# Four transformer blocks on one core: a new static order for the main part, a scan with other matmuls between its steps, and a last attention with masked keys

## What was changed

It has three parts. In the main part the scheduler's durations are written anew, and it picks the next task by its earliest start plus a small offset for the sequence (`AGE`) and for the kind of task (`NUDGES`, drawn from 17 seeds). In the scan the loop is unrolled, and each step's matmul is followed on TensorE by one matmul more: for 64 steps a fourth of the last part's keys and values of one sequence, for the other steps one of 208 columns whose result is not used. VectorE takes the keys out of PSUM twice, each time times a mask on the partitions, and the values once. In the last part the keys, the values and the spreading of queries are therefore gone; a unit is now four heads, whose scores are four matmuls with 32 rows of contraction and 256 columns, in two row groups; the maxima are taken over four heads at once, the turned input is copied by VectorE and no longer by ScalarE, and three sequences are in flight.

```diff
-HOP, NEAR, SWITCH = 0.15, 0.2, 1.3
+HOP, DRAIN, SWITCH = 0.05, 0.15, 1.3
+AGE = 0.2
+NUDGES = (1966, 18445, 10849, 79328, 24187, 63472, 81082, 92253, 3503, 96880, 66341, 29442, 16408, 2079, 89334, 93030, 84360)
...
+def nudged(kinds, seeds):
+    back = dict.fromkeys(sorted(kinds), 0.0)
+    for seed in seeds:
+        x = (seed * 7919 + 12345) % 2147483647
+        few, wide = (0.02, 0.06, 0.2)[seed % 3], (0.2, 0.6, 2.0)[seed // 3 % 3]
+        for k in back:
+            x = x * 48271 % 2147483647
+            y = x * 48271 % 2147483647
+            if x < few * 2147483647:
+                back[k] += (y / 2147483647 - 0.5) * wide
+            x = y
+    return back
...
-            first = min(start for start, _ in starts.values())
-            t = min((t for t in starts if starts[t][0] <= first + NEAR), key=lambda t: (t[4], at[t]))
+            t = min(starts, key=lambda t: (starts[t][0] + back[t], at[t]))
...
-                e = work.add("vector", "maxima", a, (u, i), p, 1.4 if a.self_attn else 1.65, s)
-                e = work.add("scalar", "exps", a, (u, i), p, 3.1 if a.self_attn else 0.75, e)
-                e = work.add("vector", "probs", a, (u, i), p, 2.0 if a.self_attn else 1.25, e)
+                e = work.add("vector", "maxima", a, (u, i), p, 1.5 if a.self_attn else 1.55, s)
+                e = work.add("scalar", "exps", a, (u, i), p, 2.25 if a.self_attn else 0.75, e)
+                e = work.add("vector", "probs", a, (u, i), p, 2.05 if a.self_attn else 1.25, e)
...
+        BESIDE = 208
+        BEGIN, EVERY = 2 * CHUNK, 11
...
+                for b in range(BATCH):
+                    eng.wait_ge(kv_full, b + 1)
+                    for j in range(2):
+                        eng.tensor_scalar(kx3[b][:, j, :, :].rearrange("p f n -> p (f n)"), psum[:, 1, 0:KT * CTX], par[:, j:j + 1], None, ALU.mult)
+                    eng.tensor_copy(v3[b][0:CTX, :], psum[0:CTX, 1, D:2 * D]).then_inc(kv_taken, 1)
...
-                with eng.Fori(0, (TOKENS - 2) // 2) as i:
-                    step(2 * i + 1)
-                    step(2 * i + 2)
+                def idle(bank):
+
+                    eng.matmul(psum[:, bank, 0:BESIDE], beside[:, 0:P], beside[:, 0:BESIDE], start=True, stop=True)
...
+                for n in range(1, TOKENS - 1):
+                    if n == CHUNK + 1:
+                        preload(last)
+                    step(n)
+                    b, piece = divmod(n - BEGIN, EVERY)
+                    if n < BEGIN or b >= BATCH or piece >= 2 * KT:
+                        idle(0 if n > CHUNK else last)
+                    elif piece < KT:
+                        keys_of(b, piece)
+                    else:
+                        values_of(b, piece - KT)
...
                 def scores(_, u, b):
 
-                    ft, g = units3[u]
+                    ft, i = UNITS3[u]
                     key = ("s", u, b)
-                    ready(key, (qbd_ready, (ft, b, 2 * g + 1)), *([] if u else [(k3_ready, b)]))
-                    eng.matmul(banks3.tile(key)[0:CTX, :], kT3(b)[:, ft, :], kbd3(b)[:, 2 * g:2 * g + 2, :],
-                               start=True, stop=True).then_inc(*banks3.filled(key))
+                    ready(key, *([] if u else [(q3_ready, (b, KT - 1))]))
+                    for j in range(2):
+                        for r in range(2):
+                            g = slice(64 * i + 32 * r, 64 * i + 32 * r + 32)
+                            mm = eng.matmul(banks3.pair(key)[0:CTX, r, j * TOKENS:(j + 1) * TOKENS], kx3[b][g, j, ft, :],
+                                            qT3(b)[g, ft, :], start=True, stop=True)
+                    mm.then_inc(*banks3.filled(key))
...
-                    eng.tensor_reduce(nmax[0:CTX, r, 0:2], banks3.tile(key)[0:CTX, :].rearrange("p (h n) -> p h n", h=2),
+                    eng.tensor_reduce(nmax[0:CTX, r, 0:4], banks3.pair(key)[0:CTX].rearrange("p r (j n) -> p (r j) n", j=2),
                                       X, ALU.max, negate=True).then_inc(*max3_ready.next((u, b)))
```

More of the change, by code:

```diff
@@ L18 @@
 STREAMS = 3
-TWO = 2
+LATE = 3
 HID = 1024
@@ L88, in dense_of @@
     if a is None:
-        return {"keys": 1.2, "values": 1.5, "dec": 2.0, "turn": 1.0, "scores": 1.5, "weigh": 1.5, "drive": 1.0}.get(kind, 4.0)
+        return {"keys": 1.2, "values": 1.5, "dec": 2.0, "turn": 1.0, "scores": 0.75, "weigh": 1.5, "drive": 1.0}.get(kind, 4.0)
     name = a if isinstance(a, str) else a.name
@@ L95, in dense_of, with kind_of @@
             "turn_max": 1.0 if name == "mh" else 0.5, "scores_t": {"sa": 1.0, "ca": 0.75}.get(name, 1.5)}.get(kind, 4.0)
+def kind_of(task):
+    engine, kind, a, _, _ = task
+    return f"{engine} {kind} {a if a is None or isinstance(a, str) else a.name}"
+def nudged(kinds, seeds):
[10 more added lines that the diff above has]
+    return back
 class Plan:
     def __init__(self):
-        self.us, self.after, self.fills, self.lag = {}, {}, {}, {}
+        self.us, self.after, self.fills, self.lag, self.nudges = {}, {}, {}, {}, ()
     def add(self, engine, kind, what, part, p, us, *after, fills=(), lag=0.0):
         task = (engine, kind, what, part, p)
-        self.us[task], self.after[task], self.fills[task], self.lag[task] = us, [t for t in after if t], fills, lag
+        self.us[task], self.after[task], self.fills[task] = us, [t for t in after if t], fills
+        self.lag[task] = DRAIN if engine == "tensor" else lag
         return task
@@ L131, in order @@
         at = {t: n for n, t in enumerate(sorted(self.us, key=lambda t: -rest[t]))}
+        back = nudged({kind_of(t) for t in self.us}, self.nudges)
+        back = {t: back[kind_of(t)] + AGE * t[4] for t in self.us}
         ready = [t for t in self.us if not missing[t]]
@@ L249, in norm @@
                      fills=[((name, p), 1, ("scalar", "norm", name, 0, p))])
-        return work.add("scalar", "norm", name, 0, p, 1.05, x), bias
+        return work.add("scalar", "norm", name, 0, p, 0.95, x), bias
     def out(a, p, bias, *o):
@@ L259, in project @@
         if a.quant:
-            full = work.add("scalar", what, a, 0, p, 0.75, full, *before)
+            full = work.add("scalar", what, a, 0, p, 0.85, full, *before)
             return work.add("vector", what, a, 0, p, us, full)
@@ L264, in quantised @@
     def quantised(a, p, hT, bias):
-        q = project(a, p, hT, "vector", "queries", 0.55, earlier(p, "scalar", "store", None, 0) if a is A1 else None)
-        q = work.add("pool", "spread", a, "q", p, 1.05, q)
+        q = project(a, p, hT, "vector", "queries", 0.45, earlier(p, "scalar", "store", None, 0) if a is A1 else None)
+        q = work.add("pool", "spread", a, "q", p, 0.7, q)
         if a.self_attn:
[L268 to L271, removed]
+            k = project(a, p, hT, "vector", "keys", 0.5)
+            v = work.add("pool", "zeros", a, 0, p, 0.5, earlier(p, "tensor", "weigh", CA, (KT - 1, 0)))
+            v = project(a, p, hT, "vector", "values", 1.0, q, v)
+            k = work.add("pool", "spread", a, "k", p, 1.5, k)
         else:
@@ L274, in quantised @@
                          earlier(p, "tensor", "scores", A2, (len(A2.units) - 1, 1)))
-            v = work.add("vector", "values", a, 0, p, 0.35, context[a, "values"], ("tensor", "weigh", A1, 1, p))
+            v = work.add("vector", "values", a, 0, p, 0.45, context[a, "values"], ("tensor", "weigh", A1, 1, p))
         turned, rounds, evacuated, weighed, o = {}, {}, [], None, []
@@ L299, in quantised @@
                 evacuated = []
-                o.append(work.add("scalar", "outputs", a, ft, p, 0.5, weighed))
+                o.append(work.add("scalar", "outputs", a, ft, p, 0.55, weighed))
         return out(a, p, bias, *o)
     def soft(a, p, hT, bias):
-        q = project(a, p, hT, "scalar", "queries", 1.15 if a.heads == 16 else 0.75)
+        q = project(a, p, hT, "scalar", "queries", 1.25 if a.heads == 16 else 0.9)
         if a.self_attn:
-            k = project(a, p, hT, "scalar", "keys", 1.15)
-            v = project(a, p, hT, "scalar", "values", 1.2)
+            k = project(a, p, hT, "scalar", "keys", 1.5)
+            v = project(a, p, hT, "scalar", "values", 0.9)
         else:
@@ L310, in soft @@
             if a is CA:
-                v = work.add("scalar", "values", a, 0, p, 0.7, v, ("tensor", "weigh", SA, (KT - 1, TT - 1), p))
+                v = work.add("scalar", "values", a, 0, p, 0.6, v, ("tensor", "weigh", SA, (KT - 1, TT - 1), p))
         weighed, o = {}, []
@@ L318, in soft @@
                                  fills=[(("s", a.name, part, p), 2, ("vector", "maxima", a, part, p))])
-                    m.append(work.add("vector", "maxima", a, part, p, 1.25 if a.self_attn else 1.0, s))
+                    m.append(work.add("vector", "maxima", a, part, p, 1.15 if a.self_attn else 0.8, s))
             t = work.add("tensor", "turn_max", a, half, p, 0.3 if a.halves == 2 else 0.5, *m,
```

(98 more changed lines are left out.)

243 lines of the change are left out of this document (103 added, 140 removed).

## What the kernel has to compute

```python
x = _L0_xattn_ref(x, ctx, ...)   # LN, quantised self-attention, quantised cross-attention, GEGLU
x = _L1_xattn_ref(x, ctx, ...)   # RMS norms, self-attention, cross-attention, SwiGLU
x = _L2_xattn_ref(x, ctx, tok, probs, ...)
x = _L3_xattn_ref(x, ctx, ...)

# in L2, after a cross-attention with 8 heads:
U = (xn @ W_in.T + b_in) @ Bmat
def step(s, u_t):
    s = silu(s @ A.T) + u_t          # s: one row of 64 for each sequence
    return (s, s)
_, states = lax.scan(step, zeros, U.transpose(1, 0, 2))
x = residual + einsum('tbs,sh->bth', states, Cmat)
x = x + (program_probs.mean(axis=1) @ W_prog.T + b_prog)[:, None, :]

# L3:
q = dec @ Wq;  kk, v = split(enc @ Wkv, 2)          # 16 heads of 16
attn = softmax(einsum('bihd,bjhd->bijh', q, kk) / 4, axis=1)   # over the decoder's tokens
y = dec + einsum('bijh,bjhd->bihd', attn, v) @ Wfc + bfc
return layernorm(y) * gamma + beta
```

## The kernel as it stood

| | before |
|---|---|
| time, median of 3 runs | 3063.52 us (3044.8 to 3069.33) |
| profiled execution: time | 3032.12 us |
| profiled execution: span | 3030.4 us |
| TensorE busy, matmuls | 2663.9 us (88%) |
| VectorE busy | 1787.2 us (59%) |
| ScalarE busy | 1388.1 us (46%) |
| GpSimd busy | 878.0 us (29%) |
| mean granted clock of TensorE | 0.938 |
| scan, first to last step | 2500.8 to 2730.4 us |

### Profiler output for the unedited kernel

The page is one execution under the profiler, slowest core; times in us unless marked ns, Lnnn a source line. Parts: engine busy times, 40 slices in busy tenths (PEclk is TensorE's granted clock), DMA queues, the critical chain, the costliest instruction groups (busy, mean ns, idle before and its releaser), DMA issues. The chain is left out here.

```text
span 3030.4 us, 50406 instructions
## 1 busy us (share of the span) xinstructions
PE 2663.9 (88%) x18092; PEld 1968.6 (65%) x18092; DVE 1787.2 (59%) x4271; ACT 1388.1 (46%) x3588; POOL 878.0 (29%) x1096
## 2 busy tenths in 40 slices
PE   5799999999999999999999999999999974449997
PEld 4577676767676767677777777777767653335443
DVE  3975667666667676667576667575764320005776
ACT  2545455445454554555454454445453312225554
POOL 3540223323232232322232323232321010006676
PEclk9899999999999999999999899999999995559999
DMA  4230101111111111111111111111110010001110
GB/s 190 57 54 3 24 20 34 29 24 34 21 34 27 30 27 27 27 26 28 26 27 26 27 27 30 23 30 23 29 24 10 6 42 0 0 0 38 37 33 23
DMA packets 222419, 90.65 MB, mean 30 GB/s; under 512 B 205280, under 2 KB 212784, under 8 KB 221424
## 3 DMA queue, kind: packets, MB, share of 16 engines
q1 hardware_dynamic: 215728, 67.68, 11.3%
q10 hardware_dynamic: 6464, 19.93, 1.8%
HBM read 27.80 MB, written 9.44 MB: 12 GB/s over the span
## 5 line engine op out<-in xcount | busy, mean ns | idle before, releaser
L1097 PE MATMUL psum<-hT,w_l 128*128 128x256 f32 x2048 | 465.6, 382 | 13.7 <-ACT hT L1433 13.6
L1097 PEld LDWEIGHTS psum<-hT,w_l 128*128 128x128 f32 x2048 | 382.7, 190 | 75.3 <-ACT hT L1433 14.9
L1131 PE MATMUL psum<-w_l 128*128 128x256 f32 x1524 | 382.4, 397 | 7.0 <-ACT work L1557 5.9
L1557 ACT ACTIVATE work<-psum,nbias,qs 128x256 f32<-128x256 f32 x512 | 281.5, 567 | 150.5 <-DVE nbias L1269 147.7
L1131 PEld LDWEIGHTS psum<-w_l 128*128 128x128 f32 x1524 | 287.8, 196 | 67.7 <-issue 18.3
L1573 ACT ACTIVATE work<-psum 128x1024 f32<-128x1024 f32 (+1 forms) x224 | 220.7, 1021 | 241.4 <-PE psum L1029 215.8
L817 POOL TENSOR_TENSOR rstd<-ms,half 128x2 f32<-128x2 f32 (+1 forms) x144 | 101.2, 704 | 629.3 <-DVE ms L1190 483.2
L1266 DVE TENSOR_REDUCE nmax<-psum 128x4 f32<-128x1024 f32 (+1 forms) x192 | 206.5, 1076 | 69.9 <-PE psum L977 69.7
L857 POOL TENSOR_SCALAR work<-work 128x1024 f32<-128x1024 f32 x128 | 136.0, 1062 | 369.2 <-DVE work L1363 345.8
L922 PE MATMUL psum<-hT,w_l 128*128 128x256 f32 x896 | 214.9, 386 | 28.1 <-ACT hT L1433 27.3
L1109 PE MATMUL psum<-w_l,work 128*128 128x256 f32 x1024 | 227.5, 380 | 10.1 <-ACT hT L1433 6.9
(11 more groups left out here) (187 smaller groups left out, 4844.2 us busy)
## 6 DMA issues: line engine op xcount, KB each, us to landing
w_l<-in_w_l ACTq DMA_DIRECT2D x1, 5120.0 KB, 25.6
x_res<-in_x SPq DMA_DIRECT2D x16, 256.0 KB, 2.7
res<-x_res ACTq DMA_DIRECT2D x16, 256.0 KB, 3.3
w_l<-res SPq DMA_DIRECT2D x16, 256.0 KB, 2.8
out<-w_l ACTq DMA_DIRECT2D x16, 256.0 KB, 2.0
w_l<-in_w_l ACTq DMA_DIRECT2D x1, 3072.0 KB, 14.0
work<-work SPq DMA_TRANSPOSE x192, 3.1
w_l<-in_w_l SPq DMA_DIRECT2D x2, 1024.0 KB, 8.4
```

What stands on the lines that cost most here:

```text
L1097: mm = eng.matmul(banks.tile(key)[:, h * TOKENS:(h + 1) * TOKENS], w1[:, k, h, m * P:(m + 1) * P], hT[p][:, k, :], start=(k == 0), stop=(k ...
L1131: eng.matmul(psum[:, bank, 0:TOKENS], w[0][:, 0:P], w[0][:, 0:TOKENS], start=True, stop=True)
L1557: ins = eng.activation(e[:, h * TOKENS:(h + 1) * TOKENS], s[:, h, :], ACT.Exp, bias=nbias[:, r, h:h + 1], scale=qs[:, ATTENTIONS.index(a), ...
```

## Timing with the edit

Run time went down by 8.7%.

| | before | after |
|---|---|---|
| time, median | 3055.61 us | 2796.57 us (2789.05 to 2821.8) |
| ratio | | 0.913, 95% interval 0.907 to 0.919 |
| profiled execution: time | 3032.12 us | 2821.8 us |
| main part, to ScalarE's table load for the scan | 2477 us | 2325 us |
| from there to the scan's last Silu | 253 us | 220 us |

The ratio is taken from fast runs alone: it leaves out the profiled execution and takes in one more of 2777.86 us, so it is not the quotient of the two medians. The profiled execution after ran 25 us above the median of its kernel, mostly in the main part: two later executions with the same main part left it at 2290 and 2303 us.

A forecast was written before the change was run, and what follows sets the result against it. It took TensorE, then VectorE, to bound the last part, and latency and order the main part; 3064 - 70 (last part) - 55 (scan) - 60 (main part) = 2878 us, between 2790 and 2960.

The forecast's parts named there:

- The reason given for the main part: Main part: latency and order, not an engine, set the time; 382 us of TensorE's 2159 busy are unused matmuls, VectorE 66%.
- the guess of 2.5%: Main part: the gain taken for the offsets, 60 us, said not to be readable on the chip.
- the three terms: Gains that add up: last part 70 us, scan 55 us, main part 60 us.
- a full clock: Scan: matmuls between steps raise the clock from 0.50 to the neighbouring parts' level; step's matmul falls to about 0.2 us.
- the term for the 208 columns: Scan: the unused matmul takes about 0.40 us and fits behind the step's matmul; a step takes 0.65 to 0.70 us.
- the way to a slower kernel that the forecast named: Scan filler fails to raise the clock, 60 us lost; new order misfits, 115 us: about 3170 us; chance of slower 0.03.
- the old bound: Last part: TensorE, busy 262 of 284 us, falls to about 160 us as scores, keys and values shrink or leave.
- that step: Last part: VectorE at about 180 us becomes the bound, so the part takes 215 us, a gain of 70.

## Review

### Why the forecast had the direction right and the size too small

**The main cause of the gain is the new order of the main part, worth 6.9 of the 8.7 per cent, some 200 us.** The forecast gave it 60 us, 2.5% of the main part. With the main part put back to its old order and the rest left new, the kernel took 2995 us, 0.982 of the time before; the whole change takes 2797 us, 0.913. Step by step: the durations and hand-over times written anew, under the old rule, gave 1.7 points; picking by earliest start with a small cost for later sequences gave 1.4; the searched offsets by kind of task gave 3.8, more than both. The shares hold for this sequence of steps; another sequence was not tried. The scheduler fixes the PSUM banks and the unused matmuls along with the order, and the banks were not varied by themselves.

**The reason given for the main part was right; the term was mis-sized.** The forecast said that no engine but the order sets the time there, since 382 us of TensorE's time were unused matmuls and VectorE was busy 66%. The runs bear it out: the gaps of TensorE (idle time plus unused matmuls) went from 512 to 264 us. Cutting the kernel before from 762 unused matmuls to 171, in the same order, made it slower, 1.009 of its time, and 208 of the 238 us taken away came back as idle time, so for the most part they marked the waits and were not the wait. What failed was the guess of 2.5%, for which the forecast gave no working and which spoke of the offsets alone: it took an eighth of a room of 512 us that the profile showed, and a new order took half of it. One planned duration could have been held against the profile too: the exponentials of the quantised self-attention stood in the old plan with 3.1 us for four instructions whose mean was 567 ns, 2.3 us together; the new plan has 2.25.

**The errors of the three terms partly cancelled.** The forecast had 60 us for the main part, 55 for the scan and 70 for the last part; some 200, 33 and 25 came. The main part was some 140 us too small and the other two together 67 too large, so the sum was nearer than its terms, and that is luck.

**Part of the gaps won came back as a lower clock.** TensorE's time in the main part apart from unused matmuls was 1865 us at a granted clock of 0.98 before. With the new order it was 1960 us at 0.93 in the profiled execution, and 1942 at 0.94 and 1926 at 0.95 in two later ones, whose gaps were 261 and 263 us. In the old order with most of the unused matmuls taken out it was 1938 us at 0.92. No run held the clock in the main part of the changed kernel, so what the clock costs there in time is read, not shown.

**The scan gained about 33 us, not 55, since the unused matmul does not fit behind the step's.** The forecast stood on a full clock, and that was right: a matmul between the steps raised the clock from 0.50 to 1.00, and from the step's matmul to the Silu it went from 0.55 to 0.32 us. What failed was the term for the 208 columns, taken as about 0.40 us that fit behind the step's matmul. They take 0.62 us, and from the Silu's end to the next matmul it went from 0.17 to 0.26 us, so a step is 0.77 us and not 0.65 to 0.70. With 128 columns, in the first five steps of that run and at the same clock of 1.00, the unused matmul took 0.49 us, that hand-over 0.12 and the step 0.64, a little below the forecast. Over the 190 steps that have the 208 columns, 0.13 us each is some 25 us, an estimate, about what was missing. But 128 columns did not hold the clock: it fell to 0.50 after these steps, a step then took 1.05 us, and the kernel 2878 us in its one run. So the way to a slower kernel that the forecast named was real.

**The last part gained about 25 us, not 70, and the cause is open in part.** The forecast removed the old bound, TensorE, at some 160 us, and took VectorE at about 180 us as the new one, with the part at 215 us. VectorE is busy 171 us, near the forecast, but over 255 us, so the bound did not pass to it: that step failed. TensorE did not fall to 160 us but to 212, and four of its groups still make 49% of the chain of work that ended last. The scores took 64.5 us and not 56, and the relieved engine ran at a granted clock of 0.80, which the forecast had not asked for: the projection of the queries, the weighing and the output projection took 133 us for 98. Unused matmuls put into the last part brought the clock to 0.96 and the projection of the queries from 46.5 to 33 us, but the part only to 267 us from 270 to 276; they are themselves some 34 us of the chain, so what the clock alone is worth is not shown. The order of the last part was not varied, and how the rest is shared between the clock and the waits among TensorE, VectorE and ScalarE stays open.

### What to carry to other kernels

Where no engine is full, add up the busiest engine's idle time and its unused work, and take that as the room of a new order; here a searched order took half of it. Before relying on a static order, hold its planned durations against the profile's means, and do not expect these to be all: here they gave 1.7 points and the rule and the offsets 5.2. When work is put between two dependent steps to hold the clock, price it by what it takes there, 0.62 us here and not 0.40, and try widths: the width that holds the clock can be the one that delays the step. When the bound of a stretch is removed, do not fill the next engine to 85% (180 of 215 us here) without a reason: ask what the relieved TensorE's clock will be, and count the hand-overs that the old bound hid.

### What the runs showed of the hardware

TensorE can show as busy all the time and still be granted half the clock. With 128 columns in the unused matmul of the scan it was busy 95.0 of 95 us at a granted clock of 0.50, after five steps at 1.00; with 208 columns it was busy 199 of 199 us at 1.00. The narrower filler cost 90 us of scan (310 us for 220), the reverse of what fewer columns suggest. The Trainium skill, page "TensorE: Matmul & The Clock Gate", section "Part 1: The HAM clock gate", says that the clock is held at half until activity releases it and that there are two levels; this case's stretches agree on the levels, 0.50 and 1.00 in the two scans.
